# Key mask of the first cross attention: from two TensorE rows per half to two GpSimd additions, with a new order of the first pass

## The chip, the core and the metric

One NeuronCore of a Trainium2 chip runs the whole program. The metric is the device time of one execution in microseconds (us), as the median of several runs. The engines are TensorE (PE, with its weight loads shown apart as PEld), VectorE (DVE), ScalarE (ACT), GpSimd (POOL) and SyncE (SP, which issues DMA). Each engine runs its own instructions strictly in program order and waits for others on semaphores.

## What is computed

The reference is a chain of eight layers over 64 independent sequences of 128 tokens with 128 features. The change touches the first of them, a cross attention with 16 heads over 77 context keys; cut to what matters:

```python
scores = einsum('bhqd,bhkd->bhqk', qh, kh) / sqrt(D_HEAD)     # 16 heads, 128 queries, 77 keys
scores = scores + bias.transpose(2, 0, 1)[None]               # relative position bias, the same for all sequences
scores = where(key_padding_mask, scores, -1e9)                # one mask row of 77 keys for each sequence
attn   = softmax(scores, axis=-1)
out    = einsum('bhqk,bhkd->bhqd', attn, vh) ... @ Wo.T
```

The second layer, a causal self attention (128 x 128 scores, 16 heads) with rotary positions, and the routing of its mixture of experts run in the same pass of the kernel. The remaining layers come later and are not touched.

## The kernel before, in words

The function `part_1a` is the first pass. One sequence is one *element* e; the pass works on several elements at once, in turns. What one engine does in a turn is written out by hand in a string: `PE_A`, `ACT_A`, `DVE_A` and `POOL_A` list step names, and `name@n` means that in turn p the step handles element p - n. `Order` unrolls such a string over 64 elements, and `go_through` runs it, so the order of the steps on each engine is fixed by these tables and by nothing else. Every step raises its engine's semaphore, and a step that needs another engine's step waits for its number.

The prefixes are: `x0` cross attention, `x0a` and `x0b` its two halves of 8 heads; `f0` self attention with `f0a`, `f0b`; `fc` the routing and scatter of the mixture of experts. The steps of a half are, in their order of dependence:

- `S` (PE): the scores into PSUM, into `xs` for x0 and `fs` for f0. Two blocks of four heads each multiply a 32-row slice of the queries with a block-diagonal key tile (`kblk0` and `kblkf`, built on GpSimd by the steps `x0.kblk` and `f0.kblk`). Half a uses rows 0 to 63 of TensorE's array, half b rows 64 to 127.
- `add` (DVE): for x0 the position bias `bias0`, for f0 the causal mask, from PSUM into the probability buffer `prob0` or `probf` in SBUF; `max` (DVE): the row maxima; `less` (DVE, x0b alone): subtracts them.
- `exp` (ACT): x0a and both f0 halves take eight activations with the maximum as bias, x0b takes one.
- `PT` (PE), `PTc` (ACT): transpose of the probabilities and its copy to SBUF; `PV` (PE), `yg` (ACT): product with the values and its copy; then `ygT`, `rden`, `y`, `yT`, `o` and the residual `x`.

The key mask of x0 is in `drop_bf`, a bf16 tile with 0 or -1e30 for each key of each sequence. In `S` of each half, two more matmuls with one contraction row (line 649) add it to the scores in PSUM: a row of ones times the mask row, repeated for four heads.

Two normalizations cross from VectorE to GpSimd and back: VectorE's `stats` and `aggr`, GpSimd's `eps` (a tiny addition) and `rstd` (a power), and VectorE's `norm` (`fc.norm` writes `xnc`, `f0.h` writes `h0`). `fc.T` (PE) and `fc.xT` (ACT) carry `xnc` on, and `f0a.PT` (PE) waits for `fc.xT`, since both use the PSUM tile `fp`. `f0b.PT` waits for `f0a.yg` for the same reason. `f0.rden` is VectorE's first step after `f0.ygT`. GpSimd also adds the residual (`fc.z`) and issues the scatter of routed rows (`fc.scatter`).

Of the kernel before, what the change touches and what calls it, by code (L numbers as in the profile page):

```python
# [90 lines left out]
def go_through(order, chains, beside=None):  # L91
# [23 lines left out]
    f0a.max@4 x0a.add@1 f0.h@3 f0b.add@4 f0.norm@3 x0a.max@1 x0b.add@1 x0b.max@1 fc.max@6 fc.eq@6 f0.conv2@3
    f0.conv1@3 x0.stats f0.conv0@3 x0.aggr fc.first@6 f0.rden@5 fc.pick@6 x0.rden@2 f0.y@5 x0.y@2 fc.taken@6 x0.norm
    f0.rope@3 f0.qk@3 x0.x@2 fc.slot@6 f0.x@5 f0.stats@2 fc.stats@5 fc.slot_i@6 f0.aggr@2 fc.aggr@5 x0b.less@1
    fc.norm@5 f0a.add@3 x0.kT x0.qT f0b.max@4
# [2263 lines left out]
```

## Time and profile before

| | us |
|---|---|
| median of 3 runs | 2906.64 (2906.25 to 2918.45) |
| profiled execution | 2907.73 |
| its span in the trace | 2905.9 |
| first pass in it, roughly | 0 to 1075 |
| of that, the steady stretch | 115 to 1010 |

In the steady stretch the turns repeat to within a few hundredths of a microsecond, and TensorE's granted clock is 1.00 throughout. Before it the first elements fill the stages; after it the last elements drain (1010 to 1075 us, granted clock 0.54). In the rows, "L659" is line 659 of the kernel, "out<-in" are the names of the tiles without their ring numbers, and the bracket at the end of a timeline row is the idle time of that engine just before the instruction, with the instruction that ended it.

### The profile page before, as it was taken

The page shows a single profiled execution, that of the slowest core. Times are in us where ns is not written, and L with a number is a line of the kernel's source. Part 1 is how long each engine was busy: PE and PEld are TensorE (multiplying, and loading weights), DVE is VectorE, ACT ScalarE, POOL GpSimd, SP SyncE. Part 2 cuts the span into 40 slices and gives each one's busy share as a digit, 9 for nine tenths or more (in the row PEclk, how much of TensorE's full clock was granted, in tenths as well). Part 3 has the DMA queues.
Part 4 walks back from the last instruction along what each step waited for, and adds up shares of the span by engine and source line. Part 5 has one row for each costly group of instructions (what it writes and reads, how often), then busy time and mean ns, then how long its engine had stood idle before and what let it go on. Part 6 is the DMA issues. An engine that isn't in the chain of part 4 may idle for free. (4 is left out here: it accounts for less than half of the span.)

```text
span 2905.9 us, 77863 instructions
## 1 busy us (share of the span) xinstructions
...
## 2 busy tenths in 40 slices
...
DMA packets 177545, 91.10 MB, mean 31 GB/s; under 512 B 46258, under 2 KB 173940, under 8 KB 177170
## 3 DMA queue, kind: packets, MB, share of 16 engines
...
## 5 line engine op out<-in xcount | busy, mean ns | idle before, releaser
L2282 DVE TENSOR_TENSOR th<-tf,p_x 128x2048 f32<-128x2048 f32 (+1 forms) x192 | 470.0, 2450 | 5.8 <-ACT tf L2106 5.5
L2130 ACT ACTIVATE th<-th 128x2048 f32<-128x2048 f32 (+1 forms) x192 | 393.1, 2047 | 2.5 <-DVE th L2282 2.4
L2069 POOL TENSOR_TENSOR tl<-tf 128x1536 f32<-128x1536 f32 (+1 forms) x128 | 368.4, 2878 | 5.9 <-ACT tf L2106 5.9
L564 ACT ACTIVATE probf<-probf,colf 128x128 f32<-128x128 f32 x1024 | 313.2, 393 | 0.0
L2186 PE MATMUL p_rho<-th,late_w_row 128*32 128x128 f32 x6656 | 237.9, 279 | 0.0
L1674 PE MATMUL acc<-xnT_all,wT 128*128 128x512 f32 x384 | 181.3, 625 | 29.6 <-DVE tmax L1866 13.2
L454 POOL TENSOR_SCALAR col<-col 128x1 f32<-128x1 f32 x64 | 13.7, 214 | 391.0 <-DVE colc L889 342.4
L2138 ACT ACTIVATE tl<-tl 128x1536 f32<-128x1536 f32 (+1 forms) x128 | 196.1, 1532 | 0.0
L2186 PEld LDWEIGHTS p_rho<-th,late_w_row 128*32 128x32 f32 x6656 | 184.9, 110 | 14.0
L1096 POOL TENSOR_SCALAR col<-col 128x1 f32<-128x1 f32 x256 | 56.8, 222 | 268.8 <-DVE col L1385 191.8
L568 ACT COPY probTf<-fp 128x1024 f32<-128x1024 f32 x128 | 129.5, 1012 | 45.5 <-PE fp L712 45.5
L1674 PEld LDWEIGHTS acc<-xnT_all,wT 128*128 128x128 f32 x384 | 73.5, 198 | 135.0 <-issue 83.0
L712 PE MATMUL fp<-ident,probf 128*128 128x128 f32 x1024 | 142.2, 284 | 23.5 <-ACT ygf L571 20.5
L864 DVE TENSOR_TENSOR probf<-fs,causal 128x1024 f32<-128x1024 f32 x128 | 155.2, 1213 | 6.2 <-PE fs L700 6.2
L659 PE MATMUL xp<-ident,prob 128*77 128x128 f32 x1024 | 141.4, 282 | 20.8 <-DVE colc L905 19.5
L659 PEld LDWEIGHTS xp<-ident,prob 128*77 128x77 f32 x1024 | 113.6, 150 | 68.4 <-issue 66.6
L712 PEld LDWEIGHTS fp<-ident,probf 128*128 128x128 f32 x1024 | 114.5, 145 | 66.1 <-ACT ygf L571 47.7
L1099 POOL TENSOR_TENSOR col<-col,minus_half 128x1 f32<-128x1 f32 x256 | 146.2, 571 | 21.3
L700 PE MATMUL fs<-kblkf,qTf 32*128 32x512 f32 x512 | 148.1, 655 | 2.6 <-POOL kblkf L473 2.6
L867 DVE TENSOR_REDUCE colf<-probf 128x8 f32<-128x1024 f32 x128 | 149.2, 1203 | 0.0
L2028 POOL MEMSET cxT<- 128x51 f32 x9 | 0.8, 141 | 300.9 <-POOLq L1590 300.8
L2245 PE MATMUL p_y<-w_pair,xm 128*128 128x128 f32 x1024 | 139.7, 293 | 0.0
...
## 6 DMA issues: line engine op xcount, KB each, us to landing
...
cxT<-in_ctxT SPq DMA_DIRECT2D x128, 38.5 KB, 2.0
...
```

The source lines that it names most:

```text
L564: last = nc.scalar.activation(scores, scores, ACT.Exp, bias=colf[s][:, 16 + HALF * hf + h:17 + HALF * hf + h])
L659: last = nc.tensor.transpose(xp[0:KEYS, h // GROUP, (h % GROUP) * TOK:(h % GROUP + 1) * TOK], prob0[s][:, hf, h * KEYS:(h + 1) * KEYS], id ...
L700: last = nc.tensor.matmul(fs[:, b, :], qTf[s][g0:g0 + GROUP * HDIM, :], kblkf[s][g0:g0 + GROUP * HDIM, :, :], start=True, stop=True, tile_ ...
L712: last = nc.tensor.transpose(fp[:, h // GROUP, (h % GROUP) * TOK:(h % GROUP + 1) * TOK], probf[s][:, hf, h * TOK:(h + 1) * TOK], ident[:])
L864: nc.vector.tensor_tensor(scores, fs[:].rearrange("p b (h k) -> p (b h) k", h=GROUP), causal[:].unsqueeze(1).to_broadcast([128, HALF, TOK] ...
L867: nc.vector.tensor_reduce(colf[s][:, 16 + HALF * hf:16 + HALF * (hf + 1)], scores, X_AXIS, ALU.max, negate=True).then_inc(dve_done, DVE_L. ...
L1674: last = nc.tensor.matmul(acc[n][:, k, :], wT[:, m, k * CH:(k + 1) * CH], xnT_all[:, i * TTILE:(i + 1) * TTILE], start=True, stop=True)
L2069: nc.gpsimd.tensor_tensor(tl[i % NP][:, 0:shape[1], :], tf[s][:, POOLED[n]:POOLED[n + 1]].unsqueeze(2).to_broadcast(shape), tf[s][:, FEAT: ...
L2130: nc.scalar.activation(b, b, ACT.Tanh).then_inc(act_done, ACT_L.did(f"t{c}.tanh", e))
L2138: nc.scalar.activation(b, b, ACT.Tanh).then_inc(act_done, ACT_L.did(f"u{n}.tanh", e))
L2186: last = nc.tensor.matmul(p_rho[ROWS * b:ROWS * (b + 1), 0:TOK], w_row[:, ROWS - 1 - a:2 * ROWS - 1 - a], tanh[:, k, :], start=(a == 0), s ...
L2282: nc.vector.tensor_tensor(th[i % NT][:, 0:shape[1], :], tf[s][:, CHUNK[n]:CHUNK[n + 1]].unsqueeze(2).to_broadcast(shape), p_x[r][:, AT:AT ...
```

## The change

Three things are done.

1. The two mask matmuls of each half go. GpSimd has a new step for each half, `x0a.bias` and `x0b.bias`, which writes `bias0` plus the mask (`drop_bf`, repeated over the heads) into the half's part of `prob0`. VectorE's `add` then reads `prob0` in place of `bias0` and waits for that step. The step waits for the transposes of the element three before, which is the last reader of that buffer.
2. GpSimd waits for the set-up of the mask and the bias before its first step.
3. The four tables have a new order. The exponential steps stay as they are.

```diff
-    fc.rank@6 x0.o@2 f0.o@5 x0.T x0a.PT@1 f0a.S@3 x0.qkv fc.T@5 x0a.PV@1 f0a.PT@4 f0b.S@3 x0a.S x0b.PT@1 f0a.PV@4
-    x0b.S f0b.PT@4 x0b.PV@1 f0.T@2 fc.route@5 f0b.PV@4 x0.ygT@1 f0.ygT@4 f0.qkv@2 x0.yT@1 f0.yT@4
+    f0.yT@5 x0.o@2 f0.o@5 fc.rank@6 x0.T x0a.PT@1 f0a.S@3 x0.qkv fc.T@5 x0a.PV@1 f0a.PT@4 x0a.S x0b.PT@1 x0b.S
+    f0a.PV@4 f0b.S@3 f0.T@2 f0b.PT@4 x0b.PV@1 fc.route@5 f0b.PV@4 x0.ygT@1 f0.ygT@4 f0.qkv@2 x0.yT@1
 ...
-    fc.eps@6 fc.rstd@6 fc.scatter@7 x0.kblk@1 fc.z@6 f0.eps@3 f0.rstd@3 x0.eps x0.rstd f0.kblk@3
+    x0b.bias@1 fc.scatter@7 x0.eps x0.rstd x0a.bias f0.kblk@3 fc.eps@5 fc.rstd@5 f0.eps@2 fc.z@5 f0.rstd@2 x0.kblk
 ...
+            def x0_half(hf):
+                p = f"x0{'ab'[hf]}"
+
+                def chain(e):
+                    s = e % NX
+                    if e >= NX:
+                        pool.wait_ge(pe_done, PE_L.value(f"{p}.PT", e - NX))
+                    nc.gpsimd.tensor_tensor(prob0[s][:, hf, :].rearrange("p (h k) -> p h k", h=HALF), bias0[:, HALF * hf:HALF * (hf + 1), :],
+                                            drop_bf[:, e * KEYS:(e + 1) * KEYS].unsqueeze(1).to_broadcast([128, HALF, KEYS]), ALU.add).then_inc(pool_done, POOL_L.did(f"{p}.bias", e))
+                    yield
+                return chain
 ...
+            pool.wait_ge(setup_dve, 4)
+            pool.wait_ge(setup_act, 3)
 ...
-                        nc.tensor.matmul(xs[:, b, 0:SIDE], qT0[s][g0:g0 + GROUP * HDIM, :], kblk0[s][g0:g0 + GROUP * HDIM, :, :],
-                                         start=True, stop=False, tile_position=(g0, 0))
-                    for b in range(2):
-                        g0 = (2 * hf + b) * GROUP * HDIM
-                        last = nc.tensor.matmul(xs[:, b, 0:SIDE], ones_bf[g0:g0 + 1, :], drop_bf[g0:g0 + 1, e * KEYS:(e + 1) * KEYS].unsqueeze(1).to_broadcast([1, GROUP, KEYS]),
-                                                start=False, stop=True, tile_position=(g0, 0))
+                        last = nc.tensor.matmul(xs[:, b, 0:SIDE], qT0[s][g0:g0 + GROUP * HDIM, :], kblk0[s][g0:g0 + GROUP * HDIM, :, :],
+                                         start=True, stop=True, tile_position=(g0, 0))
 ...
-                    nc.vector.tensor_tensor(scores.rearrange("p (b n) -> p b n", b=2), xs[:, :, 0:SIDE],
-                                            bias0[:, HALF * hf:HALF * (hf + 1), :].rearrange("p (b h) k -> p b (h k)", b=2), ALU.add).then_inc(dve_done, DVE_L.did(f"{p}.add", e))
+                    dve.wait_ge(pool_done, POOL_L.value(f"{p}.bias", e))
+                    by_bank = scores.rearrange("p (b n) -> p b n", b=2)
+                    nc.vector.tensor_tensor(by_bank, xs[:, :, 0:SIDE], by_bank, ALU.add).then_inc(dve_done, DVE_L.did(f"{p}.add", e))
```

TensorE, steady turn, from `f0a.PT` (`fp<-ident,probf`) to the next but one transpose; `xs<-kblk,qT` is `S` of x0, `fs<-kblkf,qTf` is `S` of f0. Before:

```order
L712 MATMUL fp<-ident,probf 128x128 x8
L700 MATMUL fs<-kblkf,qTf 128x512 x2
L645 MATMUL xs<-kblk,qT 128x308 x2
L649 MATMUL xs<-drop_bf,ones_bf 128x308 x2
L659 MATMUL xp<-ident,prob 77x128 x8
L610 MATMUL fp<-probTf,vaugf 32x128 x8
L645 MATMUL xs<-kblk,qT 128x308 x2
L649 MATMUL xs<-drop_bf,ones_bf 128x308 x2
L712 MATMUL fp<-ident,probf 128x128 x8
```

and after:

```order
L722 MATMUL fp<-ident,probf 128x128 x8
L659 MATMUL xs<-kblk,qT 128x308 x2
L669 MATMUL xp<-ident,prob 77x128 x8
L659 MATMUL xs<-kblk,qT 128x308 x2
L624 MATMUL fp<-probTf,vaugf 32x128 x8
L710 MATMUL fs<-kblkf,qTf 128x512 x2
L682 MATMUL xs<-ident,xnf 128x128
L722 MATMUL fp<-ident,probf 128x128 x8
```

The four mask matmuls are gone, `f0b.S` has moved from just ahead of `x0a.S` to behind `f0a.PV`, and it and `f0.T` (`xs<-ident,xnf`) now stand between `f0a.PV` and `f0b.PT`.

GpSimd, steady turn, from `f0.kblk` (`kblkf`) on; `colc` is `fc.eps` and `fc.rstd`, `colf` is `f0.eps` (two instructions) and `f0.rstd`, `x<-x,h` is `fc.z`. Before:

```order
L473 TENSOR_TENSOR kblkf<-kTf,ingroup 128x512
L454 TENSOR_SCALAR colc<-colc 128x1
L457 TENSOR_TENSOR colc<-colc,minus_half 128x1
L486 DMA rows<-xnc,slots 33152x128
L487 MEMSET colc 128x1
L464 TENSOR_TENSOR kblk<-kT,ingroup 128x308
L482 TENSOR_TENSOR x<-x,h 128x128
```

and after:

```order
L485 TENSOR_TENSOR kblkf<-kTf,ingroup 128x512
L454 TENSOR_SCALAR colc<-colc 128x1
L457 TENSOR_TENSOR colc<-colc,minus_half 128x1
L453 TENSOR_SCALAR colf<-colf 128x1
L454 TENSOR_SCALAR colf<-colf 128x1
L494 TENSOR_TENSOR x<-x,h 128x128
L457 TENSOR_TENSOR colf<-colf,minus_half 128x2
L464 TENSOR_TENSOR kblk<-kT,ingroup 128x308
L475 TENSOR_TENSOR prob<-bias,drop_bf 128x616
L498 DMA rows<-xnc,slots 33152x128
```

`x0.kblk` has moved behind `f0.eps`, `fc.z` and `f0.rstd`, which all stood behind it; the scatter has moved behind it, and the new addition stands between the two.

VectorE, steady turn, from `x0b.less` (`prob<-prob,col`) on; `xnc` is `fc.norm`, `probf<-fs,causal` an `add` of f0, `h<-x,colf` is `f0.h`. Before:

```order
L818 TENSOR_TENSOR prob<-prob,col 128x616
L769 TENSOR_SCALAR xnc<-h,colc 128x128
L864 TENSOR_TENSOR probf<-fs,causal 128x1024
L792 COPY kT<-xs 128x77
L794 TENSOR_SCALAR qT<-xs 128x128
L867 TENSOR_REDUCE colf<-probf 128x8 x2
L808 TENSOR_TENSOR prob<-xs,bias 128x616
L769 TENSOR_SCALAR h<-x,colf 128x128
```

and after:

```order
L829 TENSOR_TENSOR prob<-prob,col 128x616
L779 TENSOR_SCALAR xnc<-h,colc 128x128
L878 TENSOR_REDUCE colf<-probf 128x8
L802 COPY kT<-xs 128x77
L804 TENSOR_SCALAR qT<-xs 128x128
L779 TENSOR_SCALAR h<-x,colf 128x128
L875 TENSOR_TENSOR probf<-fs,causal 128x1024
L820 TENSOR_TENSOR prob<-xs,prob 128x616
```

`f0.h` has moved ahead of the two additions, to just behind the query copy, and one maximum and one addition of f0 have changed places around the key copy.

## Rows read from the trace of the kernel before

**Rows 1.** Windows, 115 to 1010 us: length, then busy PE, PEld, DVE, ACT, POOL; clock.

```profile
115.00:1010.00 895.00, 840.13 (x8961) 599.30 (x8963) 825.33 (x2394) 815.21 (x2332) 379.41 (x696) 1.00 0.14 38
```

**Rows 2.** What VectorE waited for, 200 to 900 us: total us, times, longest.

```profile
DVE xnc L769 <- POOL colc L457: 34.5, 45, 0.8
DVE colf L775 <- PE fp L596: 9.1, 46, 0.3
```

**Rows 3.** Timeline of one turn: start, length, engine, line, operation, count, [idle before <-releaser].

```profile
392.96 0.26 DVE L775 RECIPROCAL colf<-fp 128x16 f32<-128x16 f32 x1 [0.19 <-PE fp L596]
...
395.41 1.04 POOL L473 TENSOR_TENSOR kblkf<-kTf,ingroup 128x512 f32<-128x512 f32 x1 [1.71 <-DVE kTf L850]
...
396.34 0.77 DVE L818 TENSOR_TENSOR prob<-prob,col 128x616 f32<-128x616 f32 x1
396.51 0.68 POOL L454 TENSOR_SCALAR colc<-colc 128x1 f32<-128x1 f32 x1
...
397.27 0.57 POOL L457 TENSOR_TENSOR colc<-colc,minus_half 128x1 f32<-128x1 f32 x1
...
397.87 0.40 DVE L769 TENSOR_SCALAR xnc<-h,colc 128x128 f32<-128x128 f32 x1 [0.77 <-POOL colc L457]
...
399.33 1.06 PE L712 MATMUL fp<-ident,probf 128*128 128x128 f32 x8
...
399.63 0.69 POOL L464 TENSOR_TENSOR kblk<-kT,ingroup 128x308 f32<-128x308 f32 x1 [0.41 <-DVE kT L792]
...
401.34 2.44 ACT L564 ACTIVATE probf<-probf,colf 128x128 f32<-128x128 f32 x8
...
401.92 0.78 DVE L808 TENSOR_TENSOR prob<-xs,bias 128x616 f32<-128x616 f32 x1
...
403.69 0.35 ACT L571 COPY ygf<-fp 128x256 f32<-128x256 f32 x1
...
404.18 1.06 PE L712 MATMUL fp<-ident,probf 128*128 128x128 f32 x8 [0.27 <-ACT ygf L571]
...
408.27 0.26 DVE L775 RECIPROCAL colf<-fp 128x16 f32<-128x16 f32 x1 [0.20 <-PE fp L596]
```

**Rows 4.** Timeline, the same turn: score and value matmuls of TensorE.

```profile
396.68 1.13 PE L700 MATMUL fs<-kblkf,qTf 32*128 32x512 f32 x4
...
397.73 0.49 PE L626 MATMUL xs<-xnT,w_xa 128*128 128x128 f32 x2
...
400.32 0.70 PE L700 MATMUL fs<-kblkf,qTf 32*128 32x512 f32 x2
...
400.38 0.79 PE L645 MATMUL xs<-kblk,qT 32*128 32x308 f32 x4
...
401.00 0.30 PE L649 MATMUL xs<-drop_bf,ones_bf 1*128 1x308 bf16 x2
...
402.41 0.64 PE L610 MATMUL fp<-probTf,vaugf 128*32 128x128 f32 x16
...
402.98 0.79 PE L645 MATMUL xs<-kblk,qT 32*128 32x308 f32 x4
...
405.85 0.30 PE L672 MATMUL xs<-ident,xnf 128*128 128x128 f32 x1
```

**Rows 5.** Groups by line and shape, 200 to 900 us: busy us, mean ns, idle before.

```profile
L457 POOL TENSOR_TENSOR colf<-colf,minus_half 128x2 f32<-128x2 f32 x46 | 33.4, 725 | 3.8
...
L649 PE MATMUL xs<-drop_bf,ones_bf 1*128 1x308 bf16 x184 | 27.8, 295 | 0.0
...
L482 POOL TENSOR_TENSOR x<-x,h 128x128 f32<-128x128 f32 x46 | 20.7, 450 | 0.0
...
L454 POOL TENSOR_SCALAR colf<-colf 128x1 f32<-128x1 f32 x46 | 10.5, 229 | 2.9
```

**Rows 6.** Timeline, one turn of the ramp: GpSimd beside a VectorE step.

```profile
53.89 1.04 POOL L473 TENSOR_TENSOR kblkf<-kTf,ingroup 128x512 f32<-128x512 f32 x1 [2.85 <-DVE kTf L850]
...
54.47 1.11 DVE L818 TENSOR_TENSOR prob<-prob,col 128x616 f32<-128x616 f32 x1
```

More of the change, by code:

```diff
@@ L106 @@
 PE_A = """
-    fc.rank@6 x0.o@2 f0.o@5 x0.T x0a.PT@1 f0a.S@3 x0.qkv fc.T@5 x0a.PV@1 f0a.PT@4 f0b.S@3 x0a.S x0b.PT@1 f0a.PV@4
-    x0b.S f0b.PT@4 x0b.PV@1 f0.T@2 fc.route@5 f0b.PV@4 x0.ygT@1 f0.ygT@4 f0.qkv@2 x0.yT@1 f0.yT@4
+    f0.yT@5 x0.o@2 f0.o@5 fc.rank@6 x0.T x0a.PT@1 f0a.S@3 x0.qkv fc.T@5 x0a.PV@1 f0a.PT@4 x0a.S x0b.PT@1 x0b.S
+    f0a.PV@4 f0b.S@3 f0.T@2 f0b.PT@4 x0b.PV@1 fc.route@5 f0b.PV@4 x0.ygT@1 f0.ygT@4 f0.qkv@2 x0.yT@1
 """
 ACT_A = """
-    f0.yT@5 f0a.exp@4 f0.v@3 x0.xT x0a.PTc@1 fc.xT@5 x0.v x0b.exp@1 x0a.yg@1 f0a.PTc@4 f0b.exp@4 f0a.yg@4 x0b.PTc@1
-    f0b.PTc@4 f0.xT@2 x0b.yg@1 f0b.yg@4 x0a.exp x0.yT@1
+    f0b.yg@5 x0a.exp@1 x0.yT@2 f0.yT@5 f0a.exp@4 f0.v@3 x0.xT x0a.PTc@1 fc.xT@5 x0b.exp@1 x0.v x0a.yg@1 f0a.PTc@4
+    f0b.exp@4 f0a.yg@4 x0b.PTc@1 f0.xT@2 f0b.PTc@4 x0b.yg@1
 """
 DVE_A = """
[L115 to L118, printed above, removed]
+    f0.aggr@3 x0b.less@2 fc.norm@6 f0b.max@5 x0.kT@1 x0.qT@1 f0.h@3 f0a.add@4 x0a.add@1 f0.norm@3 x0a.max@1
+    x0b.add@1 fc.slot_i@7 f0a.max@4 f0b.add@4 f0.conv2@3 x0.stats f0.conv1@3 fc.max@6 fc.eq@6 x0.aggr fc.first@6
+    f0.conv0@3 x0b.max@1 f0.rden@5 x0.rden@2 x0.y@2 f0.y@5 fc.pick@6 x0.norm f0.rope@3 fc.taken@6 f0.qk@3 x0.x@2
+    f0.x@5 fc.stats@5 f0.stats@2 fc.aggr@5 fc.slot@6
 """
 POOL_A = """
-    fc.eps@6 fc.rstd@6 fc.scatter@7 x0.kblk@1 fc.z@6 f0.eps@3 f0.rstd@3 x0.eps x0.rstd f0.kblk@3
+    x0b.bias@1 fc.scatter@7 x0.eps x0.rstd x0a.bias f0.kblk@3 fc.eps@5 fc.rstd@5 f0.eps@2 fc.z@5 f0.rstd@2 x0.kblk
 """
```

2 lines of the change are left out of this document (1 added, 1 removed).

## The prediction, made before the run

> **What bounds the kernel now.** I read the windows first, then the waits by engine, then the timeline of one turn. The first pass has a steady stretch of 895 us in which TensorE is busy for 840, VectorE for 825, ScalarE for 815 and GpSimd for 379 [rows 1]. One turn takes 408.27 - 392.96 = 15.31 us, from one f0.rden to the next [rows 3], so the stretch holds 895 / 15.31 = 58.5 turns. Per turn that is 14.4 us of TensorE, 14.1 of VectorE, 13.9 of ScalarE and 6.5 of GpSimd. No engine is full, so the turn is set by a loop through several of them, and the reader should look for the waits that lie on one chain.
>
> VectorE waits in only two places: 34.5 us in 45 turns (0.77 each) ahead of fc.norm, and 9.1 in 46 (0.20 each) ahead of f0.rden [rows 2]. Without both it would take 14.34 us. Both lie on one loop, which I read backward from f0.rden at 408.27: it waited for f0b's last transposes on TensorE, these for f0b.PT at 404.18, this for the copy f0a.yg at 403.69, this stands on ScalarE behind the exponentials at 401.34, these go back to f0a.PT at 399.33, this to fc.norm at 397.87, this to GpSimd's fc.rstd and fc.eps, these to f0.kblk, and this to VectorE's run from f0.rden on [rows 3].
>
> For the sums I put zero at the start of f0.kblk, 395.41. Then fc.eps runs 1.10 to 1.78, fc.rstd 1.86 to 2.43, fc.norm starts at 2.46, f0a.PT at 3.92, x0.kblk runs 4.22 to 4.91, f0b.PT starts at 8.77, f0.rden at 12.86, and the next f0.kblk 2.45 us behind that, at 15.31 [rows 3].
>
> A part of the first wait is contention. fc.eps, a step of one element per row, takes 0.68 us beside VectorE's x0b.less (two inputs in SBUF, 0.93 to 1.70) and ends just behind it [rows 3]; the same kind of step takes 0.23 elsewhere [rows 5], 0.45 less. In the ramp it was the other way round: x0b.less, started at 54.47 in the middle of f0.kblk, took 1.11 in place of 0.77 [rows 3, 6]. The Trainium skill ("SBUF — State Buffer", section "Who interferes with whom") says that a VectorE instruction with two SBUF inputs contends with a GpSimd one that reads SBUF, and that the second to issue blocks; both rows agree.
>
> **What goes.** Four mask matmuls per turn, 27.8 us in 46 turns, 0.60 each turn [rows 5]. That is the most that the removal can give, 58.5 x 0.60 = 35 us, and the path sees little of it. Those of x0a started at 401.00 and ended at 401.30, inside f0b.S, which runs from 400.32 for some 1.13 us, as f0a.S does alone [rows 4]; f0b.S covers them. Those of x0b stood ahead of an f0b.PT that waited for f0a.yg anyway [rows 3].
>
> **What GpSimd gets.** Two additions of 616 elements. No row shows one. 308 elements took 0.69 us and 512 took 1.04 [rows 3], 1.7 ns more for each element, so 616 gives 1.22; the bounds are 0.69 and twice 1.04, 2.1. GpSimd goes from 6.5 to some 8.9 us of a turn. x0b.bias stands behind x0.kblk and its reader x0b.add comes over 2 us later; x0a.bias falls into GpSimd's long idle stretch, a turn ahead of its reader. Each has room up to about 2.5 us, so I cost both, and VectorE's two added waits, at nothing; at the upper bound they still fit, and if they did not, x0b.add and all of VectorE behind it would wait for the excess. VectorE's own add keeps one PSUM and one SBUF input: nothing. The scatter behind x0b.bias, and VectorE's slot steps, have a turn of room: nothing. The wait for the set-up comes once.
>
> **What moves, and what is late next.** Two moves touch the loop.
>
> First, does the wait ahead of fc.norm go? VectorE's slots copy moves away and one aggregation moves behind the slot step, so fc.aggr is earlier. But fc.eps still stands behind f0.kblk, which ends at 1.04, and x0b.less is still reached at about 0.9 to 1.0, ahead of fc.eps at 1.10. So fc.eps is blocked as now and fc.norm stays at about 2.46. I count no gain.
>
> Second, x0.kblk. Now it runs at 4.22, as soon as VectorE's key copy lets it [rows 3]. Afterwards GpSimd does f0.eps, fc.z and f0.rstd first. From the end of fc.rstd at 2.43, with 0.07 between instructions as now: two small ones at 0.23, to 3.03; fc.z 0.45, to 3.55; f0.rstd 0.73, to 4.35 [rows 5]; x0.kblk 0.69, to 5.10. Then x0a.S starts 0.06 later, as 400.38 follows 400.32, and takes 0.79, to 5.95 [rows 3, 4]; x0a.add 0.78, from 5.98 to 6.76 [rows 3]. x0b.S follows at 6.90 (0.14, as f0b.PT follows f0a.yg) [rows 3].
>
> Behind x0b.S now stand f0a.PV, f0b.S and f0.T before f0b.PT comes. The step behind a score step of x0 starts 0.62 later (401.00 - 400.38); behind f0a.PV 0.57 later, in a row where the next step waited for x0a.add, so I take 0.50; behind f0a.S, which is as large as f0b.S, 1.05 later (397.73 - 396.68); f0.T is 0.30 long, I take 0.25 [rows 4]. Sum: 6.90 + 0.62 + 0.50 + 1.05 + 0.25 = 9.32 for f0b.PT, against 8.77. Here is the real price: f0b.S and x0a.S use different rows of the array and ran side by side (400.32 and 400.38, both over within some 1.13), and now each stands alone. The steps behind f0b.PT keep their order, so f0.rden, and the turn, come 0.55 later: 15.86 us.
>
> The bounds: if each of the last three spacings is 0.1 us shorter than I took it, 0.25 is left; with 0.57 and 0.30 as in the rows it is 0.67. I keep 0.55, since nearly all of it is spacings that were measured. 58.5 x 0.55 = 32 us. Ramp and drain I leave as they are.
>
> **The rivals.**
>
> *No change, about 2912.* If fc.eps came ahead of x0b.less it would take 0.23 and not 0.68, and everything from fc.rstd on would be 0.45 earlier, which leaves 0.10 of the 0.55: +6 us. x0b.less would only have to start 0.2 later than I think. Against: the VectorE steps ahead of it are fewer than now. The lower bound of the spacings, 15 us, lies at the edge of this case too.
>
> *Faster, about 2873.* TensorE is the bound, and the loop only its shadow: then the turn falls by the 0.60 us of the mask rows, 35 us. For: it is the busiest engine [rows 1]. Against: its steps on the loop wait (0.27 ahead of f0b.PT [rows 3]), and separate f0b.S and x0a.S take back more than 0.60. It decides if x0.kblk is done by about 4.5 in place of 5.1 and the spacings are the least ones.
>
> *Slower still, about 2962.* VectorE's f0.h would start at about 4.4, the moment f0.rstd ends, just when x0.kblk starts. If they contend as x0b.less and f0.kblk did [rows 6], either x0.kblk is up to 0.3 later or VectorE, and with it x0a.add, up to 0.6: in the middle 0.4 more, 58.5 x 0.4 = 23 us on top. Against: f0.h has one tensor input, and no row shows such a step held up. The same page and section count single-input operations in two-port modes among those that contend; by that, this rival holds.
>
> *GpSimd's addition is dear.* It decides only above 2.5 us, twice my estimate; I give it 0.03 within the rival above.
>
> **How the numbers follow.** The profiled execution took 2907.73 us (span 2905.9), 1.1 above the median of 2906.64; I add to the median. The likeliest case gives 2906.6 + 32 = 2939 us, with 2921 (0.25 per turn) to 2946 (0.67) of its own; chance 0.44. Slower still 0.18, no change 0.22, faster 0.16. The range from 2882 to 2966 leaves out most of the faster case and the end of the dearest one. About 0.5%, 14.5 us or 0.25 us per turn, is what a measurement of this kernel can tell from no change: faster 0.16, same 0.22, slower 0.62.
>
> **What would show it.** Right: turns of 15.7 to 16.0 us; fc.eps still near 0.68 and VectorE still waiting some 0.7 ahead of fc.norm; x0.kblk ending near 5.1; f0b.PT no longer waiting for f0a.yg, with f0b.S and f0.T close ahead of it; VectorE waiting 0.4 or more ahead of f0.rden; TensorE's busy time per turn not lower by 0.60. Wrong: fc.eps at 0.23, x0a.S as early as now, or a turn under 15.1. f0.h well over its present length, or started behind x0.kblk, would show the dearer rival. GpSimd's additions over 2.5 us would be the last one.

## The result, and the profile after

The changed kernel takes 2944.92 us (median of 4 runs, 2940.72 to 2945.72) beside 2911.72 us for the kernel before on the same chip. The ratio is 1.0117 with a 95% interval of [1.0093, 1.0141]: slower, by 33 us. 2939 us had been forecast, in a range from 2882 to 2966.

The same stretch of the windows as in [rows 1], after (length, then busy PE, PEld, DVE, ACT, POOL; clock):

```profile
115.00:1010.00 895.00, 845.91 (x8427) 576.41 (x8427) 819.89 (x2301) 794.80 (x2243) 521.92 (x786) 1.00 0.14 37
```

A turn, from one f0.rden to the next, is now 15.93 us, so this stretch holds 56.2 turns. TensorE is busy for 15.05 us of each (14.4 before), VectorE for 14.6 (14.1), GpSimd for 9.3 (6.5). TensorE lost 0.60 us of mask rows per turn and is busy for longer all the same: matmuls that ran side by side before now run apart. (In the order before, taking the mask rows away lowers its busy time only from 14.43 to 14.35 us of a turn, experiment 1: there they ran beside other matmuls too.) 58.5 turns of 0.62 us more make 36 us; 33 were measured.

VectorE's waits between 200 and 900 us, the rows that answer to [rows 2] (us in total, times, longest):

```profile
DVE xnc L779 <- POOL colc L457: 32.2, 44, 0.8
DVE colf L785 <- PE fp L610: 21.0, 43, 1.6
```

The wait ahead of fc.norm is still there, 0.73 us each (0.77 before). The one ahead of f0.rden is 0.49 each, where it was 0.20.

One turn of the timeline, answering to [rows 3] (start, length, engine, line, operation, count, idle time before and what ended it). In order: f0.kblk, x0b.less, fc.eps, fc.norm, f0.rstd, the key copy x0.kT, f0a.PT, x0.kblk, f0.h, x0b.bias, f0a.add, x0a.add, f0b.PT, f0b.add, f0.rden.

```profile
392.34 1.04 POOL L485 TENSOR_TENSOR kblkf<-kTf,ingroup 128x512 f32<-128x512 f32 x1 [1.62 <-DVE kTf L861]
...
393.33 0.77 DVE L829 TENSOR_TENSOR prob<-prob,col 128x616 f32<-128x616 f32 x1
393.35 0.83 POOL L454 TENSOR_SCALAR colc<-colc 128x1 f32<-128x1 f32 x1
...
394.87 0.35 DVE L779 TENSOR_SCALAR xnc<-h,colc 128x128 f32<-128x128 f32 x1 [0.77 <-POOL colc L457]
...
395.76 0.71 POOL L457 TENSOR_TENSOR colf<-colf,minus_half 128x2 f32<-128x2 f32 x1
...
396.26 0.23 DVE L802 COPY kT<-xs 128x77 f32<-128x77 f32 x1
396.26 1.06 PE L722 MATMUL fp<-ident,probf 128*128 128x128 f32 x8
...
396.56 0.70 POOL L464 TENSOR_TENSOR kblk<-kT,ingroup 128x308 f32<-128x308 f32 x1
396.60 0.75 DVE L779 TENSOR_SCALAR h<-x,colf 128x128 f32<-128x128 f32 x1
...
397.23 1.31 POOL L475 TENSOR_TENSOR prob<-bias,drop_bf 128x616 f32<-128x616 f32 x1
397.27 1.21 DVE L875 TENSOR_TENSOR probf<-fs,causal 128x1024 f32<-128x1024 f32 x1
...
398.40 0.78 DVE L820 TENSOR_TENSOR prob<-xs,prob 128x616 f32<-128x616 f32 x1
...
401.75 1.04 PE L722 MATMUL fp<-ident,probf 128*128 128x128 f32 x8
...
401.98 1.22 DVE L875 TENSOR_TENSOR probf<-fs,causal 128x1024 f32<-128x1024 f32 x1
...
405.78 0.26 DVE L785 RECIPROCAL colf<-fp 128x16 f32<-128x16 f32 x1 [0.46 <-PE fp L610]
```

And TensorE in the same turn, answering to [rows 4]: x0a.S, x0b.S, f0a.PV, f0b.S, f0.T.

```profile
397.32 0.79 PE L659 MATMUL xs<-kblk,qT 32*128 32x308 f32 x4
...
399.24 0.79 PE L659 MATMUL xs<-kblk,qT 32*128 32x308 f32 x4
...
399.96 0.64 PE L624 MATMUL fp<-probTf,vaugf 128*32 128x128 f32 x16
...
400.53 1.13 PE L710 MATMUL fs<-kblkf,qTf 32*128 32x512 f32 x4
...
401.59 0.33 PE L682 MATMUL xs<-ident,xnf 128*128 128x128 f32 x1
```

Three things are to be seen. f0.h takes 0.75 us for 0.33 and ends just behind x0.kblk, beside which it started. x0.kblk starts 4.22 us behind f0.kblk, as before, and x0a.S at 4.98, as before. And f0b.S, now at 400.53, stands alone for its 1.13 us, so that f0b.PT comes 9.41 us behind f0.kblk, not 8.77; it no longer waits for f0a.yg.

By groups, 200 to 900 us (busy us, mean ns), after: the mask addition, fc.eps, f0.h.

```profile
L475 POOL TENSOR_TENSOR prob<-bias,drop_bf 128x616 f32<-128x616 f32 x87 | 113.9, 1309 | 0.0
...
L454 POOL TENSOR_SCALAR colc<-colc 128x1 f32<-128x1 f32 x44 | 33.2, 755 | 0.0
...
L779 DVE TENSOR_SCALAR h<-x,colf 128x128 f32<-128x128 f32 x44 | 33.0, 751 | 0.0
```

f0.h before:

```profile
L769 DVE TENSOR_SCALAR h<-x,colf 128x128 f32<-128x128 f32 x46 | 15.3, 332 | 0.0
```

### The profile page after: what moved, and what is told of

Its sections match the earlier page's. It is cut to its first block and busy times, and to the rows that moved or that the text cites. A ratio compares the mean times of both kernels' runs of the same rounds, so it can differ in the third digit from the quotient of the medians.

```text
span 2938.9 us, 77608 instructions
## 1 busy us (share of the span) xinstructions
PE 2656.4 (90%) x28210; PEld 1949.7 (66%) x28210; DVE 2477.8 (84%) x6675; ACT 2249.4 (77%) x5271; POOL 1545.9 (53%) x2225
## 5 line engine op out<-in xcount | busy, mean ns | idle before, releaser
L1107 POOL TENSOR_SCALAR col<-col 128x1 f32<-128x1 f32 x256 | 56.8, 222 | 269.8 <-DVE col L1396 192.6
L475 POOL TENSOR_TENSOR prob<-bias,drop_bf 128x616 f32<-128x616 f32 x128 | 167.7, 1310 | 0.0
L498 POOL DMA_INDIRECT rows<-xnc,slots x64 | 69.9, 1092 | 167.0 <-DVE slots L919 167.0
L1129 POOL COPY w_now<-xnT_all 128x1024 f32 x67 | 69.9, 1043 | 136.4 <-PE p_io L1227 130.3
```

Source lines behind the costliest of these rows:

```text
L475: nc.gpsimd.tensor_tensor(prob0[s][:, hf, :].rearrange("p (h k) -> p h k", h=HALF), bias0[:, HALF * hf:HALF * (hf + 1), :], drop_bf[:, e * ...
```

## Two legs of a turn

To compare kernels I cut each turn in two at VectorE's f0.rden. **Leg 1** runs from the start of f0.kblk to f0.rden, through TensorE and ScalarE; **leg 2** from f0.rden to the next f0.kblk, mostly along VectorE. The table has the medians over the turns between 240 and 900 us, worked out from the timelines, with the start of f0b.PT behind f0.kblk; a turn goes here from one f0.kblk to the next. Each row is one trace. The experiments follow in the order in which they ran.

| kernel | f0b.PT | leg 1 | leg 2 | turn |
|---|---|---|---|---|
| before | 8.77 | 12.87 | 2.44 | 15.31 |
| after | 9.41 | 13.44 | 2.49 | 15.93 |
| 1: order before, mask on GpSimd | 8.77 | 12.86 | 2.50 | 15.37 |
| 2: new order, mask on TensorE | 9.55 | 13.58 | 2.48 | 16.06 |
| 3: after, f0.h behind x0a.add | 9.23 | 13.27 | 2.52 | 15.78 |
| 4: after, f0b.S cut | 8.84 | 13.13 | 2.66 | 15.78 |
| 5: the same, f0a.max behind f0b.add | 8.84 | 13.12 | 2.89 | 16.01 |
| 6: after, neighbours as before | 9.02 | 14.02 | 2.89 | 16.91 |
| 7: before, f0b.max ahead of fc.norm | 8.77 | 12.83 | 2.42 | 15.25 |
| 8: before, x0b.less behind x0.qT | 9.91 | 13.97 | 2.42 | 16.39 |
| 9: 1 with GpSimd's new order | 8.77 | 12.84 | 3.51 | 16.35 |
| 10: before, f0b.S late | 9.35 | 13.44 | 2.42 | 15.86 |
| 11: after, f0.h back and f0b.S cut | 8.78 | 13.13 | 2.65 | 15.79 |
| 12: 1 and 7 together | 8.77 | 12.83 | 2.42 | 15.25 |

## The experiments: which part of the change costs

The theory: the mask's move is nearly free, and the new order is dear, because f0b.S stands alone. The first rival: GpSimd's additions cost something themselves.

**1. The mask on GpSimd, the order before.** TensorE, ScalarE and VectorE keep their tables; the additions stand behind f0.rstd, for the element of the next turn, and wait there for f0.norm.

```diff
-    fc.eps@6 fc.rstd@6 fc.scatter@7 x0.kblk@1 fc.z@6 f0.eps@3 f0.rstd@3 x0.eps x0.rstd f0.kblk@3
+    fc.eps@6 fc.rstd@6 fc.scatter@7 x0.kblk@1 fc.z@6 f0.eps@3 f0.rstd@3 x0a.bias x0b.bias x0.eps x0.rstd f0.kblk@3
```

> The change's mask path with the order of before: TensorE, ScalarE and VectorE keep their old tables, the mask rows are gone, and GpSimd makes both additions one turn ahead, behind f0.rstd and a wait for f0.norm, so that they run beside steps with one tensor input or none from SBUF. Theory 1 (the new order costs the time: f0b.S alone behind f0a.PV, and f0.h beside x0.kblk): turn of 15.1 to 15.35 us, 0 to 12 us below before. Rival (the mask path itself costs it, through GpSimd's 2.6 us per turn or VectorE's added wait): turn of 15.7 us or more, 25 us or more above before.

Measured: 2921.66 us, ratio 1.0033 [1.0022, 1.0044]; turn 15.37. Leg 1 is 12.86, so taking 0.60 us of mask rows off TensorE gave nothing there. In the total neither side of the expectation came out: the kernel is 10.75 us above the one before, not 0 to 12 below it and not 25 or more above. In the two traces the last f0.rden comes 11.6 us later (1070.26 for 1058.70), and 6.1 of them are there at the first f0.rden already (92.96 for 86.85), ahead of the steady stretch; what costs them is open. VectorE's waits in this kernel:

```profile
DVE xnc L780 <- POOL colc L457: 35.2, 46, 0.8
DVE colf L786 <- PE fp L611: 2.3, 9, 0.8
```

The wait ahead of f0.rden is all but gone (2.3 us in all): VectorE now arrives there as late as TensorE. Leg 2 is 0.06 longer. In the medians that begins at f0.conv2, a VectorE step with one tensor input, which takes 0.34 us for 0.28 while the second addition runs on GpSimd; x0.aggr, GpSimd's x0.eps and VectorE's f0.rope behind them come 0.06 later as well.

**2. The new order, the mask on TensorE.** The four new tables on the kernel before, without the bias steps.

```diff
-    x0b.bias@1 fc.scatter@7 x0.eps x0.rstd x0a.bias f0.kblk@3 fc.eps@5 fc.rstd@5 f0.eps@2 fc.z@5 f0.rstd@2 x0.kblk
+    fc.scatter@7 x0.eps x0.rstd f0.kblk@3 fc.eps@5 fc.rstd@5 f0.eps@2 fc.z@5 f0.rstd@2 x0.kblk
```

(against the changed kernel, with its step for the mask taken out and the mask rows back)

> The new order alone: the four new tables, but the mask rows stay on TensorE and GpSimd adds nothing. Theory 1: turn of 15.95 to 16.15 us, as long as the changed kernel or a little longer, since a mask row stands behind x0b.S on the path; 37 to 49 us above before. Rival (mask path): turn near 15.3 us, as before.

Measured: 2957.8 us, ratio 1.0164 [1.0132, 1.0195]; turn 16.06. As expected: by the turn the order alone costs more than the whole change, 0.75 us for 0.62 (the intervals of the two totals just overlap). In the new order the mask rows of x0b do stand on the chain (f0b.PT 9.55 for 9.41), so there their removal gives 0.13 us of a turn; in the order before it gives none.

**3. f0.h behind x0a.add**, in the changed kernel, away from x0.kblk.

```diff
-x0.qT@1 f0.h@3 f0a.add@4 x0a.add@1 f0.norm@3
+x0.qT@1 f0a.add@4 x0a.add@1 f0.h@3 f0.norm@3
```

> The changed kernel with f0.h moved back behind x0a.add on VectorE, so that it no longer starts beside x0.kblk. If the contention of f0.h with x0.kblk is part of the price: f0.h back at 0.33 us from 0.75, x0a.add then bound by x0a.S, 0.27 us earlier; turn of 15.6 to 15.75 us, 10 to 19 us below the changed kernel. If the contention is off the path: turn of 15.9 us. If it is the whole price: turn near 15.3 us.

Measured: 2942.97 us, ratio 1.0114 [1.0082, 1.0145]; turn 15.78. f0.h is back at 0.34 us, and the turn is 0.15 shorter, not the 0.42 that f0.h gave back (0.27 had been expected for x0a.add, and a turn of 15.6 to 15.75), because a new wait takes up part of it (first row: VectorE ahead of x0a.add, second: ahead of f0.rden):

```profile
DVE prob L820 <- PE xs L659: 15.1, 44, 0.3
DVE colf L785 <- PE fp L610: 13.3, 43, 1.0
```

x0a.S ends 5.76 us behind f0.kblk and holds x0a.add there. In total at most 2 us were seen of the 9 that the turns should give, less than the spread of the runs. One turn of 18.8 us in this trace holds a wait of 2.9 us of VectorE, which the profile puts down to a DMA load (ctxT); what took the rest is open.

**4. f0b.S cut to a quarter of its columns**, in the changed kernel. Three heads of each group read old scores, so part of the computation is left out.

```diff
+                        n = GROUP if hf == 0 else 1
-                        last = nc.tensor.matmul(fs[:, b, :], ..., kblkf[s][g0:g0 + GROUP * HDIM, :, :],
+                        last = nc.tensor.matmul(fs[:, b, 0:n * TOK], ..., kblkf[s][g0:g0 + GROUP * HDIM, 0:n, :],
```

> The changed kernel with f0b.S cut to the first of its four heads per block (128 of 512 columns), all else the same; the other heads of that half then read old scores. It takes some 0.7 us out of f0b.S alone. If f0b.S on TensorE is on the path (theory 1): f0b.PT 0.5 to 0.6 us earlier, where f0a.yg holds it, turn of 15.35 to 15.6 us. If the loop runs elsewhere (VectorE's own steps, or GpSimd): turn of 15.9 us.

Measured: 2939.63 us in one run, turn 15.78, between the two expectations. f0b.PT came at 8.84, 0.57 earlier, but the turn gave back only 0.15. Two rows each explain a part of that (f0b.add and fc.route; then x0a.bias and fc.pick):

```profile
397.38 1.21 DVE L876 TENSOR_TENSOR probf<-fs,causal 128x1024 f32<-128x1024 f32 x1
...
398.69 0.35 PE L741 MATMUL fs<-w_ro,xncT 128*128 128x4 f32 x2 [0.47 <-ACT probTf L582]
...
400.74 1.31 POOL L475 TENSOR_TENSOR prob<-bias,drop_bf 128x616 f32<-128x616 f32 x1
...
401.69 0.39 DVE L906 TENSOR_SCALAR pick<-colc 128x4 bf16<-128x4 f32 x1
```

fc.route, which stands ahead of f0b.PV on TensorE and writes the PSUM tile that f0b.add reads, starts at 398.69, 0.10 behind the end of f0b.add; the row puts the release down to ScalarE's copy of f0b.PT, which ended at 398.70, so the two ran level, and experiment 5 has to tell which of them held it. Leg 1 falls by 0.31 only. And fc.pick, 0.22 us in the changed kernel, takes 0.39 and ends as x0a.bias on GpSimd does (402.08 and 402.05): leg 2 is 0.17 longer.

**5. The same with f0a.max behind f0b.add**, to shorten VectorE's route as well.

```diff
-x0b.add@1 fc.slot_i@7 f0a.max@4 f0b.add@4 f0.conv2@3
+x0b.add@1 fc.slot_i@7 f0b.add@4 f0a.max@4 f0.conv2@3
```

> The changed kernel with both routes from x0a.add to f0.rden shortened: f0b.S with 128 of its 512 columns (as in the run before, the other three heads of a group read old scores, so part of the computation is left out) and f0a.max moved behind f0b.add on VectorE. Theory of two equal routes (TensorE: x0b.S, f0a.PV, f0b.S, f0.T, f0b.PT; VectorE: h, f0a.add, x0a.add, x0b.add, f0a.max, f0b.add, then fc.route): with both cut, f0b.PV starts some 0.4 to 0.6 us earlier and the turn falls from 15.93 to 15.3-15.5, with VectorE's wait ahead of f0.rden under 0.1 us in most turns. Rival (VectorE's own list binds after the first 0.15 us, whatever stands ahead of fc.route): the turn stays at 15.7-15.8, as with f0b.S cut alone.

Measured: 2960.64 us (2 runs), turn 16.01: neither theory nor rival, but worse than both. f0b.add started 0.90 earlier, fc.route 0.54 and f0b.PV 0.22, so VectorE's way to fc.route had held TensorE in experiment 4. But f0.rden stayed at 13.12, now without a wait: VectorE itself was late. f0b.add, now the first of the two, started only at 8.73, behind the end of f0b.S at 8.68, where f0a.max had started at 8.51, and all of VectorE behind them came some 0.23 later. fc.pick took 0.63 us, the mean of 44 turns, again until x0a.bias ended, and leg 2 went to 2.89.

**6. The neighbours of the order before, in the changed kernel**, with f0b.S beside x0a.S.

```diff
-x0a.PV@1 f0a.PT@4 x0a.S x0b.PT@1 x0b.S f0a.PV@4 f0b.S@3 f0.T@2 f0b.PT@4 x0b.PV@1 fc.route@5
+x0a.PV@1 f0a.PT@4 f0b.S@3 x0a.S x0b.PT@1 f0a.PV@4 x0b.S f0b.PT@4 x0b.PV@1 f0.T@2 fc.route@5
-f0.xT@2 f0b.PTc@4
+f0b.PTc@4 f0.xT@2
-fc.norm@6 f0b.max@5 x0.kT@1 x0.qT@1 f0.h@3 f0a.add@4 x0a.add@1 f0.norm@3 x0a.max@1 x0b.add@1 fc.slot_i@7 f0a.max@4 f0b.add@4
+fc.norm@6 f0a.add@4 x0.kT@1 x0.qT@1 f0.h@3 f0b.max@5 f0a.max@4 x0a.add@1 f0b.add@4 f0.norm@3 x0a.max@1 x0b.add@1 fc.slot_i@7
```

> The changed kernel with the neighbours of the order before: f0b.S next to x0a.S again and ahead of x0b.S, f0b.PT ahead of x0b.PV, fc.norm followed by f0a.add and the key and query copies, f0a.max ahead of x0a.add, f0b.add ahead of f0.norm; the mask additions and GpSimd's new order stay. Theory (the lone f0b.S and the f0b.add that comes late behind it are the price of the new order): f0b.PT no longer ends the turn, VectorE's wait ahead of f0.rden is under 0.3 us, turn 15.3-15.6, total 2908-2925. Rival (GpSimd's new order, with x0.kblk behind f0.rstd and beside f0.h, is the price): x0a.S still waits for x0.kblk, f0.h is 0.75 us, turn 15.8-16.0, total 2938-2948.

Measured: 3014.46 us, ratio 1.0352 [1.0321, 1.0383]; turn 16.91. This one tells little, since I built a new wait into it: f0.conv2 kept its early place on VectorE, while f0.xT, whose result it reads, had moved back on ScalarE (0.87 us per turn; f0.h is 0.75 here too):

```profile
DVE hcT L848 <- ACT xnTf L523: 36.6, 42, 0.9
```

What it shows is that f0b.PT at 9.02, near its old place, is not enough when VectorE is held up behind it.

## The experiments: is the wait ahead of fc.norm worth its length?

**7. The kernel before with f0b.max in that wait.** f0b.max has one input; x0b.less, with two, goes behind fc.norm.

```diff
-    ... f0.aggr@2 fc.aggr@5 x0b.less@1
-    fc.norm@5 f0a.add@3 x0.kT x0.qT f0b.max@4
+    ... f0.aggr@2 fc.aggr@5 f0b.max@4
+    fc.norm@5 x0b.less@1 x0.kT x0.qT f0a.add@3
```

> The kernel before, mask rows on TensorE, with VectorE's order alone changed around fc.norm: f0b.max (one input) stands between fc.aggr and fc.norm, x0b.less behind fc.norm, and f0a.add behind the key and query copies. Theory (fc.norm waits because fc.eps on GpSimd is held up while VectorE does the two-input x0b.less): fc.eps takes 0.2-0.25 us in place of 0.68, fc.norm's wait of 0.77 us is gone, and the turn is 14.9-15.2, total 2888-2906. Rival (the wait only moves, since TensorE and ScalarE are as late without it): VectorE waits as much ahead of f0.rden or of another step, turn 15.2-15.4, total 2906-2918.

Measured: 2909.77 us, ratio 0.9988 [0.9973, 1.0004]; turn 15.25. Both halves of the expectation came out, one each: the theory's fc.eps and its wait, the rival's turn and total. The rival's wait elsewhere came only in part (0.30 us ahead of f0.rden for 0.20). One turn, in order f0.kblk, fc.eps, fc.norm, x0.kblk, f0a.PT, x0a.S, f0b.PT, f0.rden:

```profile
381.25 1.04 POOL L473 TENSOR_TENSOR kblkf<-kTf,ingroup 128x512 f32<-128x512 f32 x1 [1.81 <-DVE kTf L850]
...
382.35 0.22 POOL L454 TENSOR_SCALAR colc<-colc 128x1 f32<-128x1 f32 x1
...
383.28 0.38 DVE L769 TENSOR_SCALAR xnc<-h,colc 128x128 f32<-128x128 f32 x1
...
384.83 0.70 POOL L464 TENSOR_TENSOR kblk<-kT,ingroup 128x308 f32<-128x308 f32 x1 [0.21 <-DVE kT L792]
...
385.17 1.06 PE L712 MATMUL fp<-ident,probf 128*128 128x128 f32 x8
...
386.23 0.79 PE L645 MATMUL xs<-kblk,qT 32*128 32x308 f32 x4
...
390.02 1.06 PE L712 MATMUL fp<-ident,probf 128*128 128x128 f32 x8 [0.28 <-ACT ygf L571]
...
394.08 0.26 DVE L775 RECIPROCAL colf<-fp 128x16 f32<-128x16 f32 x1 [0.29 <-PE fp L596]
```

fc.eps takes 0.22 us and fc.norm waits for nothing: 0.46 of the wait was contention with x0b.less, and the rest is filled by f0b.max, which lasts 1.19 us where x0b.less lasted 0.77. But f0a.PT starts 3.92 us behind f0.kblk, x0a.S 4.98 and f0b.PT 8.77, all three as before, although fc.norm came 0.43 earlier and x0.kblk 0.64 earlier. So neither of the two holds the turn. 0.77 us of a wait were worth 0.06 of a turn, and in the total nothing that is clear of noise.

**8. x0b.less behind the query copy instead**, f0a.add at its old place.

```diff
+    ... f0.aggr@2 fc.aggr@5 f0b.max@4
+    fc.norm@5 f0a.add@3 x0.kT x0.qT x0b.less@1
```

> As the last kernel, but f0a.add stays right behind fc.norm and x0b.less comes behind the query copy, so that f0b.S is released no later than before and x0b.exp some 1.2 us later. Theory (fc.norm's wait comes from x0b.less): fc.eps 0.2-0.25 us and no wait ahead of fc.norm here too; ScalarE then waits for x0b.less, and the turn is 15.0-15.4, total 2890-2918. Rival (f0b.max holds GpSimd up as well): fc.eps 0.5 us or more, fc.norm waits 0.3 us or more, turn 15.3-15.5.

Measured: 2989.4 us, ratio 1.0269 [1.0227, 1.0311]; turn 16.39, far above both expectations. In a stretch of 22 turns, from 455 to 831 us, the time from one f0.rden to the next is 17.5 us in every second one, with a mean granted clock of 0.91, and 16.6 in the others, with 0.99; the rest, but for one, are 16.4, with 1.00. The theory's step is right, fc.eps is 0.22 again, but x0b.less now meets x0.kblk and fc.z on GpSimd:

```profile
394.10 1.33 DVE L818 TENSOR_TENSOR prob<-prob,col 128x616 f32<-128x616 f32 x1
394.74 1.01 POOL L482 TENSOR_TENSOR x<-x,h 128x128 f32<-128x128 f32 x1
```

x0b.less takes 1.33 us for 0.77, and fc.z, which starts in the middle of it, 1.01 for 0.45. ScalarE's x0b.exp waits 1.32 us for it, and f0b.PT comes at 9.91.

## The experiments: GpSimd's order, the place of f0b.S, and both rests

**9. Experiment 1 with GpSimd in the new order**, and without the wait of its additions for f0.norm.

```diff
-fc.eps@6 fc.rstd@6 fc.scatter@7 x0.kblk@1 fc.z@6 f0.eps@3 f0.rstd@3 x0a.bias x0b.bias x0.eps x0.rstd f0.kblk@3
+fc.eps@6 fc.rstd@6 f0.eps@3 fc.z@6 f0.rstd@3 x0.kblk@1 x0b.bias@1 fc.scatter@7 x0.eps x0.rstd x0a.bias f0.kblk@3
```

> The mask additions on GpSimd, TensorE, ScalarE and VectorE in the order before, and GpSimd in the order of the changed kernel (f0.eps, fc.z and f0.rstd ahead of x0.kblk, the scatter a turn later, x0b.bias behind x0.kblk). Theory (GpSimd's order is not the price: x0.kblk waits for the key copy and starts 4.22 us behind f0.kblk in both kernels): turn 15.3-15.5, x0.kblk at 4.2 to 4.4, total 2910-2930. Rival (GpSimd's order delays x0.kblk, as the prediction's step 4 had it, or holds VectorE up with x0b.bias right behind x0.kblk): x0.kblk at 4.4 or later or f0.h at 0.5 us or more, turn 15.6-15.9.

Measured: 3015.87 us (2 runs), ratio 1.0349 [1.0290, 1.0408]; turn 16.35, with turns of up to 22 us among them. The theory's step is right in its times: x0.kblk starts at 4.17, f0.h is 0.34 and leg 1 is 12.84. (It does not wait for the key copy there, as the expectation has it: in most turns f0.rstd and the key copy end level, at 4.08 and 4.09.) The total is wrong, for a reason that neither had: leg 2 is 3.51. These two rows are x0a.bias and fc.taken, an operation on four elements per row:

```profile
393.73 1.31 POOL L475 TENSOR_TENSOR prob<-bias,drop_bf 128x616 f32<-128x616 f32 x1
393.73 1.33 DVE L912 TENSOR_TENSOR taken<-taken,pick 128x4 bf16<-128x4 bf16 x1
```

fc.taken takes 1.33 us for 0.15, as long as the addition beside which it starts. The mean over 41 turns is 1.22 us.

The longest turns have a lower TensorE clock as well. In the eight of 19.4 to 22.1 us the mean granted clock is 0.82 to 0.69, in those of 16.35 it is 1.00. In one of them, from 272.53 to 291.96, TensorE waits 0.80 us for fc.taken and is busy for 1.77 of the 3 us from 274; from 277 to 283 the granted clock is then 0.50, the lower of its two levels (1.2 GHz, and 2.4 GHz at 1.00). There f0a.S takes 2.08 us for 1.13:

```profile
277.62 2.08 PE L710 MATMUL fs<-kblkf,qTf 32*128 32x512 f32 x4
```

**10. The kernel before, with f0b.S late.** The one move that the prediction prices, and what VectorE must do for it; mask rows, GpSimd, fc.norm, f0a.add and f0.h stay.

```diff
-f0a.PT@4 f0b.S@3 x0a.S x0b.PT@1 f0a.PV@4 x0b.S f0b.PT@4
+f0a.PT@4 x0a.S x0b.PT@1 x0b.S f0a.PV@4 f0b.S@3 f0b.PT@4
-f0a.max@4 x0a.add@1 f0.h@3 f0b.add@4 f0.norm@3 x0a.max@1 x0b.add@1 x0b.max@1
+x0a.add@1 f0.h@3 f0.norm@3 x0a.max@1 x0b.add@1 f0a.max@4 f0b.add@4 x0b.max@1
```

> The kernel before, mask rows on TensorE and GpSimd's order as it was, with the one move of the new order that the prediction prices: on TensorE f0b.S goes from beside x0a.S to behind x0b.S and f0a.PV; on VectorE f0a.max and f0b.add go behind x0b.add, as they must. fc.norm, f0a.add, the copies and f0.h keep their places. Theory (the lone f0b.S is the price of the new order): f0b.PT starts 9.2-9.5 us behind f0.kblk in place of 8.74, VectorE waits 0.4 us or more ahead of f0.rden, turn 15.7-15.9, total 2933-2946. Rival (the price is f0a.add's late place and f0.h beside x0.kblk): turn 15.3-15.5, total 2908-2922.

Measured: 2941.66 us, ratio 1.0107 [1.0066, 1.0148]; turn 15.86. One turn, in order f0.kblk, x0b.S, f0a.PV, f0b.S, f0b.PT, f0.rden:

```profile
402.92 1.04 POOL L473 TENSOR_TENSOR kblkf<-kTf,ingroup 128x512 f32<-128x512 f32 x1 [1.74 <-DVE kTf L850]
...
409.78 0.79 PE L645 MATMUL xs<-kblk,qT 32*128 32x308 f32 x4
...
410.64 0.65 PE L610 MATMUL fp<-probTf,vaugf 128*32 128x128 f32 x16
...
411.21 1.13 PE L700 MATMUL fs<-kblkf,qTf 32*128 32x512 f32 x4
...
412.27 1.09 PE L712 MATMUL fp<-ident,probf 128*128 128x128 f32 x8
...
416.36 0.26 DVE L775 RECIPROCAL colf<-fp 128x16 f32<-128x16 f32 x1 [0.23 <-PE fp L596]
```

f0b.PT comes 9.35 us behind f0.kblk, and leg 1 is 13.44, as in the changed kernel. So this move, with the places of f0a.max and f0b.add that go with it, makes a loss nearly as large, 0.55 us of a turn for 0.62, on a kernel that is otherwise the one before. It is not the same loss: in this place the mask rows stand on the chain too (experiment 2), and the changed kernel has none. The expected wait of 0.4 us ahead of f0.rden was 0.24; 0.48 of wait had moved to x0a.add instead (first row):

```profile
DVE prob L808 <- PE xs L649: 21.1, 44, 0.5
DVE colf L775 <- PE fp L596: 10.6, 44, 1.0
```

**11. f0.h back and f0b.S cut, together**, in the changed kernel (the edits of 3 and 4; part of the computation is left out as in 4).

```diff
-x0.qT@1 f0.h@3 f0a.add@4 x0a.add@1 f0.norm@3
+x0.qT@1 f0a.add@4 x0a.add@1 f0.h@3 f0.norm@3
-                        last = nc.tensor.matmul(fs[:, b, :], ...
+                        last = nc.tensor.matmul(fs[:, b, 0:n * TOK], ...
```

> The changed kernel with f0.h behind x0a.add and f0b.S with 128 of its 512 columns (the other three heads of a group read old scores: part of the computation is left out). Each alone gave a turn of 15.78 for 15.93. Theory (the collision of f0.h with x0.kblk and the lone f0b.S are two costs that add up): turn 15.5-15.65. Rival (VectorE's own list binds behind the first 0.15 us, so that the second gain is lost in waits and in collisions with the mask additions): turn 15.7-15.8, VectorE without a wait ahead of f0.rden, and fc.pick longer than its 0.14 us.

Measured: 2943.45 us, turn 15.79: the rival. f0b.PT comes at 8.78, its old place, but f0b.add starts at 9.64 whether f0.h is early or late (9.64 in the changed kernel, 9.63 in experiments 3 and 4), so leg 1 stays at 13.13, and fc.pick is 0.39 again. One sign differs: VectorE does wait ahead of f0.rden, 0.17 us. (fc.pick's 0.14 in the expectation is its length in the order before; in the changed kernel it is 0.22.)

**12. Experiments 1 and 7 together**: mask on GpSimd behind f0.rstd, and no wait ahead of fc.norm.

```diff
-    fc.eps@6 fc.rstd@6 fc.scatter@7 x0.kblk@1 fc.z@6 f0.eps@3 f0.rstd@3 x0.eps x0.rstd f0.kblk@3
+    fc.eps@6 fc.rstd@6 fc.scatter@7 x0.kblk@1 fc.z@6 f0.eps@3 f0.rstd@3 x0a.bias x0b.bias x0.eps x0.rstd f0.kblk@3
-    fc.norm@5 f0a.add@3 x0.kT x0.qT f0b.max@4
+    fc.norm@5 x0b.less@1 x0.kT x0.qT f0a.add@3
```

> Both supposed costs of the kernel before taken away together, with TensorE's and ScalarE's order as it was: the mask additions on GpSimd behind f0.rstd (as in the first experiment), and VectorE's order with f0b.max between fc.aggr and fc.norm (no wait ahead of fc.norm). Theory (a chain through TensorE and ScalarE, f0a.S, x0.qkv, fc.T, f0a.PT at 3.92 us, f0a.PTc, f0b.exp, f0a.yg, f0b.PT at 8.77 us, f0b.PV, f0.ygT, holds the way from f0.kblk to f0.rden at 12.8 to 12.9 us, whatever the mask rows and fc.norm do, and VectorE's way from f0.rden to the next f0.kblk takes 2.4 to 2.6 us): turn 15.2-15.4, total 2903-2922, no gain beyond the two alone. Rival (TensorE's mask rows and VectorE's wait each hide the other, so that only both together show): turn 14.8-15.1, total 2880-2900.

Measured: 2909.45 us beside 2918.2 (11 and 15 runs), ratio 0.9972 [0.9961, 0.9983]. Turn 15.25 and leg 1 12.83, the same as with experiment 7 alone: the theory. It is 0.3% below the kernel before, and the interval leaves 1 out, but that is less than what the prediction calls measurable, and on the same chip the kernel before took 2912.13 in an earlier session (9 runs). The traces do not bear a gain in the total out either: the last f0.rden comes at 1064.81 us here, with one turn of 20.91 us at a mean granted clock of 0.76 among them, and at 1058.70 in the kernel before. So no gain beyond 0.06 us of a turn is shown.

## Why the prediction was right, and where its steps were not

**The sum.** 0.55 us per turn were forecast and 0.62 measured. The sum is right, and the main mechanism is shown: f0b.S taken away from x0a.S makes leg 1 0.57 us longer in the kernel before (experiment 10). But not all of the 0.55 went where the prediction had it. Four kernels make a square for leg 1 in the new place of f0b.S, with or without mask rows on TensorE, with or without f0.h beside x0.kblk: 13.58 (both, experiment 2), 13.44 (mask rows alone, 10), 13.44 (f0.h alone, the changed kernel), 13.27 (neither, 3). So the late f0b.S costs 13.27 - 12.86 = 0.41 us (experiment 1 being the kernel without mask rows in the old place), f0.h's collision 0.17 more, and leg 2 adds 0.05. That is 0.63, of 0.62 in the turn. Experiment 10 fits: its 0.57 are the 0.41 and some 0.16 for the mask rows, and that it equals the changed kernel's leg 1 is chance. Experiments 2 and 3 differ from 10 in more than these two things, so the square is a good fit rather than a proof. ScalarE's new order was not tried by itself, and f0b.S was put back beside x0a.S in the new order only in experiment 6, where a new wait hides what it gives.

**The mask rows.** "The path sees little of it" is right: 0.01 us of leg 1 in the old order. In the new one they would have stood on the path, 0.14 (experiment 2 against the changed kernel).

**fc.norm.** It stayed, with fc.eps at 0.82 us in 39 of the 44 turns between 200 and 900 us; in the other 5 fc.eps took 0.22, and then fc.rstd took 1.17 for 0.57, so that nothing was gained. One of these:

```profile
281.86 0.22 POOL L454 TENSOR_SCALAR colc<-colc 128x1 f32<-128x1 f32 x1
...
282.17 1.17 POOL L457 TENSOR_TENSOR colc<-colc,minus_half 128x1 f32<-128x1 f32 x1
```

The step was right, the weight that the prediction gave it was not. It traced the loop from f0a.PT back to fc.norm; experiment 7 moves fc.norm 0.43 us earlier and f0a.PT does not move. What holds f0a.PT at 3.92 in every kernel here is TensorE's own list from f0.kblk on: f0a.S, x0.qkv, fc.T, and x0a.PV while ScalarE copies what fc.T left (fc.xT). I conclude this from its rows, which follow each other without a gap, and did not shorten one of them. The rival "no change" rested on the same wrong link: by experiment 7, in the order before, a fc.norm that waits for nothing gives 0.06, not 0.45; in the new order no such kernel was run.

**x0.kblk.** This step failed. It was to start at 4.41 behind f0.rstd and started at 4.22. The term that was mis-sized is GpSimd's way from fc.rstd through f0.rstd: 1.92 us forecast, with 0.07 between two instructions, and 1.64 measured. In the rows the steps even overlap a little: fc.z, 0.45 us long, starts at 395.35 and f0.rstd at 395.76. f0.rstd ended at 4.13 and the key copy, for which x0.kblk waited 0.41 us before, at 4.15: that the two came level, and x0.kblk at its old time, is chance. With this step, x0a.S was to start 0.18 late; it started at 4.98, as before.

**What took its place** is the rival called "slower still": f0.h did start beside x0.kblk and was held up, 0.75 us for 0.33 in all 44 turns. It was given 0.18 of chance, and its sign came in every turn; its price was mis-sized, 0.4 us forecast and 0.17 measured, because x0a.S holds x0a.add until 5.76 anyway (experiment 3). So x0a.add came at 6.06, where 5.98 had been forecast for the other reason: two errors that cancelled, which is luck. Without f0.h's collision the turn is 15.78 (experiment 3), a little below the 15.86 that were forecast.

**The spacings behind it**: x0b.S 6.90 as forecast; then 0.72, 0.57, 1.06 and 0.16 to f0b.PT for 0.62, 0.50, 1.05 and 0.25; f0b.PT at 9.41 for 9.32. What the prediction did not see is that VectorE's way to fc.route (x0b.add, f0a.max, f0b.add) had become as long as TensorE's. That is why a shorter f0b.S alone gave only 0.31 of leg 1 (experiments 4 and 5).

**GpSimd's additions** took 1.31 us each, in the bounds of 0.69 to 2.1 and near the estimate of 1.22. "I cost both at nothing" held in the changed kernel's turns to within 0.01 (leg 2 is 2.49, and 2.48 in experiment 2, which has the order without them), but by luck of place: VectorE's steps paid 0.17 (experiment 4), 0.41 (5) and 1.07 us (9) when they ran beside the addition. The prediction looked only at who waits for the addition, not at who runs beside it.

The rival "faster" fell with experiments 1 and 12: the mask rows went and leg 1 stayed. Of the signs that were to show each step, the turn, the wait ahead of fc.norm, f0b.PT without a wait for f0a.yg, 0.49 us ahead of f0.rden and TensorE's busy time came as written; fc.eps (0.82 for 0.68) and the end of x0.kblk (4.92 for 5.10) did not. One of the signs named for being wrong, x0a.S as early as now, came as well (4.98): it belongs to the x0.kblk step.
